# Idle matmuls at the front, two attention products and a cast moved in a four-part network kernel

## The edit

Five more matmuls on zeros stand behind the product of the two attention weights. The second half of group 2's attention output moves from ahead of logits 2 of unit 1 to ahead of its logits 0, and group 3's attention output from behind logits 3 of that unit to ahead of its logits 2. GpSimd's root and shift for group 1 go from unit 1 to unit 0, ahead of the first low part. The cast of the last but one step's pair to its high part goes from ScalarE to VectorE, which already made the low part of that pair; ScalarE goes on to the last pair.

```diff
--- before.py
+++ after.py
@@ -246,6 +246,7 @@
         high_tile = sem("high_tile")
         low_tile = sem("low_tile")
         low_pair = sem("low_pair")
+        last_high = sem("last_high")
         ffd_half = sem("ffd_half")
         fft_half = sem("fft_half")
         final_half = sem("final_half")
@@ -342,7 +343,7 @@
                     rsqrt(0, i)
                 if q == 3 and mixes(i - 1):
                     rsqrt(1, i - 1)
-                g = {1: 1, 2: 2, 4: 3}.get(n)
+                g = {0: 1, 2: 2, 4: 3}.get(n)
                 if g:
 
                     a_norm(GROUPS + g)
@@ -507,7 +508,8 @@
                         a_copy(GROUPS - 1)
                 else:
                     silu_pair(i, 2 * q)
-                high(i, 2 * q)
+                if n < STEPS * ROUNDS // 2 - 1:
+                    high(i, 2 * q)
                 if n == 1:
 
                     act.wait_ge(wout_low, 4)
@@ -804,7 +806,10 @@
                     unit(i, q)
 
             a = (STEPS - 2) % ABUF
-            dve.wait_ge(high_ready, STEPS * ROUNDS - 1)
+            dve.wait_ge(pair_acts, STEPS * ROUNDS - STEPS * ROUNDS // 4 - 1)
+            dve.wait_ge(acts_used, STEPS * ROUNDS - 1 - ABUF)
+            nc.vector.tensor_copy(ah[:, a, :, :], act_buf[:, a, :, :]).then_inc(last_high, 1)
+            dve.wait_ge(last_high, 1)
             nc.vector.tensor_tensor(al[:, a, :, :], act_buf[:, a, :, :], ah[:, a, :, :].bitcast(F32),
                                     ALU.subtract).then_inc(low_pair, 1)
             a = (STEPS - 1) % ABUF
@@ -912,7 +917,7 @@
             warm_up(8)
             pe.wait_ge(attn_w_in, 16)
             nc.tensor.matmul(ps[7][:, 0:D], qk_sb[:, 0, :], qk_sb[:, 1, :], start=True, stop=True).then_inc(qk_done, 1)
-            warm_up(4)
+            warm_up(9)
             pe.wait_ge(squares_in, 16)
             pe.wait_ge(qk_ready, 1)
             for slot in range(A_STEPS):
@@ -974,7 +979,11 @@
             def outputs(i, t):
 
                 s = STEPS * i + t
-                pe.wait_ge(high_ready, s + 1)
+                if s == STEPS * ROUNDS - 2:
+
+                    pe.wait_ge(last_high, 1)
+                else:
+                    pe.wait_ge(high_ready, s + 1)
                 if t == 0:
 
                     wait(pe, ffd_ready, i)
@@ -1048,8 +1057,10 @@
             def unit(i, q):
                 n = UNITS * i + q
                 for j in range(3):
+                    if n == 1 and j == 0:
+                        a_output(2, range(TILES // 2, TILES))
                     if n == 1 and j == 2:
-                        a_output(2, range(TILES // 2, TILES))
+                        a_output(3)
                     logits(i, q, j)
                 if n == 0:
                     for b in range(BPG):
@@ -1059,8 +1070,6 @@
                 logits(i, q, 3)
                 if n == 0:
                     return
-                if n == 1:
-                    a_output(3)
                 if q == 1 and mixes(i - 1):
                     mix_values(i - 1)
                 if q == 1 and i:
```

## The computation

```python
x = x + attention(layernorm(x))      # softmax((x Q')(x K')' / sqrt(128)) (x VO), rank 64
x = x + tree_ffn(layernorm(x))       # see below
x = x + mix(layernorm(x))            # decaying linear recurrence over the 256 tokens
x = x + tree_ffn(layernorm(x))       # the same weights again

def tree_ffn(x):                     # 8 trees of depth 7, 255 nodes each
    logits = x @ W_in.T + b_in       # every node of every tree
    acts = silu(logits)
    # walk each tree from the root, right where logit > 0; keep the 8 nodes on the path
    return (acts * on_path) @ W_out.T
```

## Baseline

| what | before |
|---|---|
| time, median of 3 runs | 253.47 us |
| the profiled execution: its own time, its span | 255.12 us, 253.3 us |
| TensorE matmuls busy (PE) | 244.4 us, 96% of the span |
| VectorE (DVE), ScalarE (ACT), GpSimd (POOL) busy | 202.6, 188.0, 184.5 us |
| chain that ended last: PE, DVE | 83%, 8% |
| TensorE's granted clock, 7.70 to 11.80 us, and 12.50 to 18.00 us | 0.58, 1.00 |
| stretch 36.50 to 46.00 us (units 0 and 1): PE busy | 8.40 of 9.50 us |
| stretch 46.00 to 60.00 us: PE, DVE, POOL busy | 13.93, 12.67, 13.19 of 14.00 us |
| the first eight idle matmuls, from 1.20 us | 3.60 us |
| the second product by `qk` (L901), from 15.25 us, two passes | 1.02 us |
| VectorE's cast of 128x2048 (`win_hi`, L640) | 1.22 us |

### Profiler output for the unedited kernel

How to read it: one execution, slowest core, us unless ns; L and a number is a source line. 1 busy time by engine, 2 the same in 40 slices (tenths; PEclk the granted TensorE clock), 3 DMA queues, 4 the chain that set the end, 5 groups by cost and what they waited for, 6 DMA issues and landing times.

```text
span 253.3 us, 3508 instructions
## 1 busy us (share of the span) xinstructions
PE 244.4 (96%) x1163; PEld 193.5 (76%) x1179; DVE 202.6 (80%) x430; ACT 188.0 (74%) x276; POOL 184.5 (73%) x143
## 2 busy tenths in 40 slices
PE   7799998999999999999999999999999999999994
PEld 2478885877878788887878788888878777777772
DVE  2979979887979696888969696878759795868783
ACT  2279578878988877669947996769944995778672
POOL 2441253998989796779987799679949787778760
PEclk9799999999999999999999999999999999999999
DMA  6900000000000000000000000000010001000101
GB/s 209 421 23 4 1 0 3 0 0 0 3 3 0 0 0 3 0 0 4 0 1 0 0 3 0 0 0 3 0 43 0 3 0 41 1 3 2 39 0 41
DMA packets 5201, 5.40 MB, mean 21 GB/s; under 512 B 384, under 2 KB 4672, under 8 KB 4928
## 3 DMA queue, kind: packets, MB, share of 16 engines
q1 hardware_dynamic: 4672, 4.78, 5.3%
q10 hardware_dynamic: 512, 0.40, 0.5%
HBM read 4.14 MB, written 1.05 MB: 20 GB/s over the span
## 4 chain that ended last, share of the span: by engine, by line
PE 83%; DVE 8%; DMA 2%; POOL 2%; ACT 2%; issue 2%; another core or an unknown queue 1%; DVEq 0%; SPq 0%
PE ps L972 32%; PE ps L935 10%; PE ps L937 10%; PE ps L936 10%; PE ps L829 4%; PE ps L869 2%; PE ps L856 2%; DVE leaf_side L712 2%; PE ps L968 2%; DMA xs<-in_x 2%; POOL al L336 2%; PE ps L901 2%; PE ps L846 1%; PE ps L1027 1%; PE ps L1019 1%
## 5 line engine op out<-in xcount | busy, mean ns | idle before, releaser
L336 POOL TENSOR_TENSOR al<-act_buf,ah 128x1024 fp32r<-128x1024 f32 x62 | 147.8, 2407 | 35.8 <-ACT ah L479 35.8
L479 ACT CAST ah<-act_buf 128x1024 fp32r<-128x1024 f32 x63 | 66.2, 1051 | 2.0
L471 ACT ACTIVATE act_buf<-act_buf 128x1024 f32<-128x1024 f32 x47 | 49.7, 1058 | 19.5 <-DVE act_buf L694 19.5
L935 PE MATMUL ps<-xh,win_lo 128*128 128x512 f32 x128 | 54.8, 428 | 1.0 <-DVE leaf_side L712 0.5
L972 PE MATMUL ps<-ah,wout_lo 128*128 128x512 f32 x128 | 52.3, 408 | 0.0
L937 PE MATMUL ps<-xh,win_hi 128*128 128x512 f32 x128 | 50.5, 395 | 0.0
L972 PE MATMUL ps<-ah,wout_hi 128*128 128x512 f32 x128 | 50.5, 394 | 0.0
L936 PE MATMUL ps<-xl,win_hi 128*128 128x512 f32 x128 | 50.4, 394 | 0.0
L712 DVE SCALAR_TENSOR_TENSOR leaf_side<-ps,nbias,side 128x512 bf16<-128x512 f32 x64 | 43.8, 742 | 0.0
L694 DVE SCALAR_TENSOR_TENSOR act_buf<-ps,col_sb,leaf_side 128x512 f32<-128x512 f32 x64 | 43.4, 741 | 0.0
L972 PE MATMUL ps<-al,wout_hi 128*128 128x512 f32 x128 | 40.6, 397 | 0.2 <-POOL al L336 0.2
(11 more groups left out here) (110 smaller groups left out, 304.7 us busy)
## 6 DMA issues: line engine op xcount, KB each, us to landing
xs<-in_x SPq DMA_DIRECT2D x4, 256.0 KB, 4.9
act_buf<-in_w_in SPq DMA_DIRECT2D x1, 1024.0 KB, 7.5
act_buf<-in_w_out SPq DMA_DIRECT2D x1, 1024.0 KB, 9.4
out_tokens<-xs SPq DMA_DIRECT2D x3, 256.0 KB, 2.2
bits<-in_bits_c SPq DMA_DIRECT2D x1, 576.0 KB, 10.3
sq_sb<-in_squares ACTq DMA_DIRECT2D x1, 256.0 KB, 4.6
out_tokens<-xs SPq DMA_DIRECT2D x2, 128.0 KB, 1.8
qk_sb<-in_q_k ACTq DMA_DIRECT2D x1, 64.0 KB, 3.2
```

Of the source, the lines that this page charges most:

```text
L336: nc.gpsimd.tensor_tensor(al[:, a, :, :], act_buf[:, a, :, :], ah[:, a, :, :].bitcast(F32), ALU.subtract).then_inc(low_ready, 1)
L471: nc.scalar.activation(act_buf[:, t % ABUF, :, :], act_buf[:, t % ABUF, :, :], ACT.Silu).then_inc(pair_acts, 1)
L479: nc.scalar.copy(ah[:, a, :, :], act_buf[:, a, :, :]).then_inc(high_ready, 1)
L935: nc.tensor.matmul(bank, lo, rhi, start=start, stop=False)
```

## Expected

The prediction took TensorE to bound the kernel from unit 1 on and the attention's chain to bound the front. Its terms, 1.1 + 0.9 + 0.45 = 2.4 us saved, gave 251.1 us, range 250.3 to 252.4.

## Measured

Change in run time: -0.47%.

The changed kernel took 252.18 us (median of 11 executions, 251.74 to 253.05) against 253.40 us before (median of 11 as well, one of which took 349.01 us and is left out of the ratio); the ratio is 0.9953 with a 95% interval of 0.9939 to 0.9966. That is 1.2 us faster, well inside 2%, and half of the 2.4 us that the sum foretold. The profiled execution of the kernel after took 251.84 us with a span of 250.0 us. Against the profiled execution of before (255.12 us, span 253.3 us) that is 3.3 us, far more than the medians differ, and this gap is the key to the case.

The account below looks back on a forecast made before the run.

Parts of the forecast that it names:

- The front: Before unit 1, five more idle matmuls fill TensorE's gap and keep its clock up; about 1.1 us reach the network.
- Unit 1: In unit 1, moved attention output work fills TensorE's four waits on ScalarE and VectorE; 0.9 of 1.0 us counted.
- The tail: At the end, VectorE's cast starts the low part 0.15 us earlier and ends a 0.38 us wait; 0.45 us.
- The way to the other side: In the front, nine slow idle matmuls push the transposes back 1.4 us and moves only trade waits: 254.8 us.

## Looking back

### Why the prediction held its range but only half its sum

The main cause of the 1.2 us is idle time of TensorE that was closed in two places. The attention products moved ahead of logits 0 and 2 of unit 1 save 0.85 us there (17.02 us before, 16.17 after, from the first logits to the mask of unit 2), and alone (with GpSimd's earlier root) they made the kernel 252.56 us against 253.44. The cast moved to VectorE saves 0.44 us in the tail (12.72 to 12.28 us), and alone it made 252.94 us. Together 1.3 us, and the whole change measured 1.2. The five more idle matmuls add nothing: alone they took 253.63 us against 253.44, a ratio of 1.0004 with 0.9993 to 1.0015.

- **The front, foretold as 1.1 us, was the step that failed: it was worth 0.** The forecast read a gap of 1.61 us and a granted clock of 0.58 behind it in the profile before, and took them for the kernel's habit. The fallen clock was that execution's. Two kernels with an unchanged front (only the moves, only the cast) had the clock at 1.00 from 7.70 to 11.80 us, and 26.91 and 26.90 us from VectorE's start on the second group of tokens to the first logits, the same as 26.90 with nine idle matmuls. The trace before had 28.10: for an execution whose clock falls, the term of 1.1 was sized about right. Of 29 later executions of the kernel before, one took 255.17 us with a mean clock of 0.993, like the profiled one (255.12 us, 0.993); the other 28 took 253.01 to 254.13 us at 0.997 or more. So what the five matmuls could win back is lost in few executions and not at the median.
- **Why the clock fell in that execution is open.** Its second group of tokens was late: VectorE started on it at 6.12 us, against 5.29 to 5.98 in five later traces. But with only the moves the gap was 1.49 us, nearly as long, and the clock stayed at 1.00. Late tokens are thus not shown to be the reason.
- **The range held by its width.** Its upper end, 252.4 us, lies 1.3 us above the sum, a little more than the whole term of the front. That the measured 252.18 us falls inside says nothing for the reading of the front.
- **A sign was on the page.** The profiled execution took 255.12 us, and the median to be forecast was 253.47. An execution that is 1.65 us slow must lose that somewhere that the usual one does not, and the front, with a wait on a transfer of 1.12 us and a fallen clock, was the place to look. A forecast that starts from the median and subtracts what only the profiled execution lost takes off time that the median never held.
- **A longer gap does bring the clock down.** With the four older idle matmuls taken out, TensorE sat idle for 2.71 us, the granted clock from 7.70 to 11.80 us was 0.61, mostly the lower of its two levels, and the kernel took 255.22 us. The Trainium skill, page "TensorE: Matmul & The Clock Gate", section "HAM oscillation — how this bites in real kernels", describes this: a wait between groups of matmuls lets the clock fall, and the next group starts at half speed. The trace agrees, with 1.56 us for a product that takes 1.13 at the upper level. So the four matmuls already there are worth 1.8 us at the median, not all of it shown to be the clock; five more had nothing left to protect there.
- **Unit 1, foretold as 0.9 us, gave 0.85, in part by luck.** All four waits, 1.0 us in sum, were filled with attention work whose data were there, as foretold. The forecast took 0.1 off for a nearly full VectorE. The price was higher: TensorE now waits 0.4 us for the decision of unit 2, and VectorE shows no wait of its own in the ten microseconds ahead of that decision. What made up for it was not in the sum: a matmul behind a wait took 0.50 us and not 0.39, and with the waits gone TensorE was busy 0.28 us less for as many matmuls. GpSimd's low parts did not stay ahead of TensorE everywhere either: once a load of weights waited 0.5 us for one. GpSimd's root went along with the moves and was not tried alone; that it adds nothing itself stays argued.
- **The tail, foretold as 0.45 us, gave 0.44, by other parts.** The forecast named a start of the low part 0.15 us earlier and a wait of 0.38 us that ends, which make 0.53 and not 0.45. VectorE's cast took 0.69 us (0.6 was the estimate), less than ScalarE's 1.05, and the low part starts 0.26 us earlier (9.08 to 8.82 us after the right mask of unit 30). The wait of 0.38 us is gone, but it was one of the loads of weights, which overlap the matmuls: the last matmul itself starts 0.35 us earlier (12.19 to 11.84) and takes 0.40 us where it took 0.50. The Trainium skill, page "VectorE: DVE Perf Modes", section "The perf-mode tier table (the rule you actually need)", states that a 32-bit copy within SBUF runs at twice the rate of an operation on two tensors. The trace agrees nearly, with 0.69 us for the cast and 1.23 for the subtraction of the same 128x1024.
- **The way to the other side**, nine matmuls at the slow rate that push the transposes back by 1.4 us, did not come: in the profile after they took 2.12 us together. They end at 7.49 us, when VectorE has not yet finished the fourth tile that the transposes need. ScalarE's copy of the transposes starts 2.71 us after VectorE's start on these tokens, as with four idle matmuls and the moves alone (8.00 less 5.29 us, 8.49 less 5.78), so the nine hold up nothing that counts.

### What to carry to other kernels

Before a term is read from a trace, put the profiled execution's own time beside the median: where it is above, look for what that execution lost (here a stretch of fallen clock) and leave that out of the sum. Count the matmuls on record before a wait is read from a trace: here one missing record turned 0.4 us into 0.6. Align two traces at an event of the program, such as the landing of the first data, and compare them segment by segment; a part of a change must show in its own segment and nowhere else. A wait of the bounding engine can be filled by work whose data are ready; it is then worth its length and the slower matmul behind it, less the wait that comes up where the next engine cannot follow (in unit 1 here 1.0 and 0.3 less 0.4 us).

### What the runs showed of the hardware

The same transfer of 256 KB, issued alike in all kernels, let VectorE start between 5.29 and 6.12 us in six traces. The first eight idle matmuls took 3.32 to 3.60 us in the six traces, and the attention weights' product behind them 0.48 or 0.49 us in three and 0.71 to 0.79 in the other three, though the instructions are alike up to there. The granted clock on record is 1.00 up to 4.70 us in all six, so that a clock that rises at different instants is behind these lengths is argued, not shown. The Trainium skill, page "TensorE: Matmul & The Clock Gate", section "What's actually happening", says that the number of slow matmuls at a kernel's start varies from run to run of the same kernel; the lengths agree.

A gap of 1.49 us ahead of the transposes left the clock at 1.00 in one trace, and one of 1.61 us stood before a stretch at 0.58 in another. What decides between the two was not settled. Nor do these runs show whether the five more matmuls make the rare slow front rarer: one of the 29 executions of the kernel before, which has four, had the low mean clock, none of the 24 with the moves or the cast alone, which have four too, and none of the 23 with nine. That is too few to tell.
